# Local attention blocks: scores over two PSUM banks, three tensors in one bank, and a new order of the engines' work

**Profile.** One profiled execution on the slowest core, in us unless ns is written; L12 is line 12 of the kernel. 1 busy time (PEld: TensorE's weight loads), 2 busy tenths in 40 slices (PEclk: granted clock), 3 DMA queues, 4 the chain that ended last, 5 costly groups with the idle time before them and its releaser, 6 DMA issues.

```text
span 1169.0 us, 35260 instructions; the slowest of 8 cores (1157.2 to 1169.0 us)
## 1 busy us (share of the span) xinstructions
PE 1058.2 (91%) x14466; PEld 620.4 (53%) x14466; DVE 854.9 (73%) x1486; ACT 875.1 (75%) x2234; POOL 607.3 (52%) x504
## 2 busy tenths in 40 slices
PE   6797799999999899986896999999999999957797
PEld 2532256666666566664442466566665666643354
DVE  5572589888898798872654888988889889735361
ACT  4575479999999789984273798999999998944443
POOL 3020477777767866651022777677777676520020
PEclk9999899999999999996798999999999999969776
DMA  6942201020203000000322020202011100010010
GB/s 171 260 157 91 91 8 70 21 73 3 92 3 100 2 20 3 3 3 1 89 92 90 2 74 3 92 3 67 28 35 59 32 4 3 3 39 1 16 45 5
DMA packets 28528, 56.97 MB, mean 49 GB/s; under 512 B 4188, under 2 KB 20554, under 8 KB 24528
## 3 DMA queue, kind: packets, MB, share of 16 engines
q1 hardware_dynamic: 27336, 47.83, 13.7%
q10 hardware_dynamic: 1032, 6.88, 1.7%
HBM read 46.00 MB, written 8.59 MB: 47 GB/s over the span
## 4 chain that ended last, share of the span: by engine, by line
PE 52%; DVE 8%; ACT 4%; issue 2%; DMA 1%; SPq 0%; DVEq 0%; ACTq 0%; POOL 0%
PE ps L482 9%; PE ps L527 9%; PE ps L516 5%; PE ps L543 5%; PE ps L488 2%; PE ps L583 2%; PE ps L577 2%; PE ps L570 2%; PE ps L497 2%; PE ps L561 1%; PE ps L557 1%; DVE ssq L823 1%; DVE rb L817 1%; DMA qs<-latent_query_pieces 1%; PE ps L2056 1%
## 5 line engine op out<-in xcount | busy, mean ns | idle before, releaser
L413 POOL TENSOR_TENSOR ra<-ra,rb 128x1024 f32<-128x1024 f32 x96 | 226.7, 2361 | 105.5 <-DVE rb L817 105.5
L527 PE MATMUL ps<-wvo,z 128*32 128x512 f32 x1536 | 212.9, 604 | 2.9 <-ACT vs L659 2.9
L482 PE MATMUL ps<-wq,z 128*128 128x512 f32 x384 | 184.6, 604 | 9.8 <-DVE rb L817 5.2
L424 POOL TENSOR_TENSOR qkr<-ra,inv 128x1024 f32<-128x1024 f32 x96 | 182.9, 1905 | 13.8 <-ACT inv L673 1.1
L680 ACT ACTIVATE pr<-ps,neg 128x64 f32<-128x64 f32 x768 | 168.4, 346 | 4.0 <-DVE neg L792 4.0
L809 DVE TENSOR_TENSOR ra<-ps,rope 128x1024 f32<-128x1024 f32 x96 | 117.0, 1219 | 70.8 <-ACT sq L651 70.8
L659 ACT ACTIVATE vs<-ps 128x512 f32<-128x512 f32 x192 | 113.0, 589 | 57.0 <-PE ps L527 56.6
L817 DVE TENSOR_TENSOR rb<-ps,rope 128x1024 f32<-128x1024 f32 x96 | 116.4, 1213 | 0.0
L823 DVE TENSOR_REDUCE ssq<-sq 128x16 f32<-128x1024 f32 x96 | 116.0, 1208 | 0.0
L516 PEld LDWEIGHTS ps<-kt,qt 64*32 64x32 f32 x6144 | 90.7, 107 | 47.1 <-ACT ps L687 30.5
L651 ACT ACTIVATE sq<-ps 128x1024 f32<-128x1024 f32 x96 | 98.0, 1021 | 20.3 <-PE ps L482 20.0
(11 more groups left out here) (318 smaller groups left out, 1982.7 us busy)
## 6 DMA issues: line engine op xcount, KB each, us to landing
wvo<-wvo_scratch SPq DMA_DIRECT2D x12, 1024.0 KB, 5.0
wq<-in_L_ffn_Wqkv SPq DMA_DIRECT2D x12, 1024.0 KB, 5.6
wvo_scratch<-pt ACTq DMA_DIRECT2D x6, 1024.0 KB, 9.4
w<-in_L_ffn_W SPq DMA_DIRECT2D x12, 341.0 KB
pt<-in_L_ffn_Wqkv SPq DMA_DIRECT2D x6, 512.0 KB, 8.9
pt<-in_L_ffn_Wo SPq DMA_DIRECT2D x6, 512.0 KB, 10.5
w<-in_L_ffn_W SPq DMA_DIRECT2D x12, 128.0 KB
ks<-norm_key_pieces SPq DMA_DIRECT2D x9, 96.0 KB
```

Of the source, the lines that this page charges most:

```text
L413: pool.tensor_tensor(ra[:, m % 2, :, :], ra[:, m % 2, :, :], rb[:, :, :], ALU.add).then_inc(sum_done.sem, 1)
L424: pool.tensor_tensor(qkr[:, m % 2, :, :].rearrange("p s (h c) -> p (s h) c", c=HD), ra[:, m % 2, :, :].rearrange("p s (h c) -> p (s h) c", ...
L482: pe.matmul(PJ[:, qk, :], z[:, tile_cols(n)], wq[l % 2][:, at:at + 512], start=True, stop=True).then_inc(pj_ready.sem, 1)
L527: last = pe.matmul(VP[32 * j:32 * j + 32, :], z[:, w * WIN:w * WIN + WIN], wvo[l % 2][:, j, :], start=True, stop=True)
```

**Starting point.**

- Median of 3 runs: 1168.84 us (1167.72 to 1169.02)
- Profiled execution, span of the slowest core: 1169.0 us (all cores 1157.2 to 1169.0)
- PE (matmul) busy: 1058.2 us, 91%, 14466 instructions
- DVE (VectorE) busy: 854.9 us, 73%
- ACT (ScalarE) busy: 875.1 us, 75%
- POOL (GpSimd) busy: 607.3 us, 52%
- Chain that ended last, by engine: PE 52%, DVE 8%, ACT 4%

**Computes.**

```python
def attn_layer(x, Wqkv, qs, ksc, Wo):
    q, k, v = jnp.split(x @ Wqkv, 3, -1)          # then by heads
    q, k = l2norm(q) * qs, l2norm(k) * ksc
    q = q * cos * scale + rotate_half(q) * sin * scale
    k = k * cos / scale + rotate_half(k) * sin / scale
    # windows of 32 rows, each sees itself and the one before: 64 keys
    sim = einsum('bhwie,bhwje->bhwij', bq, bk2) * 8.0
    attn = softmax(where(mask, -max, sim), -1)
    return einsum('bhwij,bhwje->bhwie', attn, bv2) @ Wo
def ffn_layer(x, g, bln, W1, b1, W2, b2):
    a, gate = jnp.split(layernorm(x) @ W1 + b1, 2, -1)
    return a * gelu(gate) @ W2 + b2
# x = attn_layer(shift_tokens(x)) + x; x = ffn_layer(shift_tokens(x)) + x
```

**Patch.** The scores of an item take two banks, 3 and 4, one for each half of the 64-row halves in which the heads' channels lie, with 256 columns used in each. In `score` the two row halves of one column strip now come one behind the other, so that an item's products go over eight array tiles of 64x32 instead of four; the heads are put on the strips in another order, and the order of `wvo`'s columns is made to fit where it is built. Transposed queries, transposed keys and the feed-forward values share bank 2. The orders of all five engines in the steady part are written anew, as rounds of one tile with two yields each; for odd items VectorE does the crossed rotation ahead of the straight one. The number of instructions per item stays the same, but for the first band, which takes two matmuls instead of one. Cut to its core:

```diff
-    N_STEPS = STEPS + 9
-    TABLE_PARTS, TABLE_STEPS = 3, (1, 3, 5)
-    PJ, TQ, TK, SB, VP, PO, FB = ps[:, 0:2, :], ps[:, 2, :], ps[:, 3, :], ps[:, 4, :], ps[:, 5, :], ps[:, 6, :], ps[:, 7, :]
+    ROUNDS = TILES + 5
+    N_STEPS = 2 * ROUNDS
+    TABLE_PARTS = 3
+    PJ, TQ, TK, SB, VP, PO, FB = ps[:, 0:2, :], ps[:, 2, :], ps[:, 2, :], ps[:, 3:5, 0:TB * KEYS], ps[:, 5, :], ps[:, 6, :], ps[:, 7, :]
     FF_WIDE, FF_ROW, FF_VAR = FB[:, 0:3 * P].rearrange("p (j c) -> p j c", j=3), FB[:, 3 * P:4 * P], FB[:, 0:P]
     FF_VALUE = TK[:, 0:3 * P].rearrange("p (j c) -> p j c", j=3)
...
         def turn_queries(m):
             pe.wait_ge(qkr_done.sem, qkr_done.at(m + 1))
-            pe.wait_ge(q_kept.sem, q_kept.at(m))
+            n, up = divmod(m, 2)
+            if up == 0:
+                if n - 1 >= 0:
+                    pe.wait_ge(k_kept.sem, k_kept.at(2 * (n - 1) + 2))
+                if 0 <= n - 3 < TILES:
+                    pe.wait_ge(fm_done.sem, fm_done.at(3 * (n - 3) + 3))
+            else:
+                pe.wait_ge(k_kept.sem, k_kept.at(2 * n + 1))
             for j in range(4):
                 last = pe.transpose(TQ[:, j * P:j * P + P], qkr[:, m % 2, 0, j * P:j * P + P], core.ident[:, :])
             last.then_inc(tq_ready.sem, 1)
 
         def turn_keys(m):
             pe.wait_ge(qkr_done.sem, qkr_done.at(m + 1))
-            pe.wait_ge(k_kept.sem, k_kept.at(m))
-            if m % 2 == 0 and 0 <= m - 6 < STEPS:
-                pe.wait_ge(fm_done.sem, fm_done.at(3 * ((m - 6) // 2) + 3))
+            n, up = divmod(m, 2)
+            if up == 0:
+                pe.wait_ge(q_kept.sem, q_kept.at(2 * n + 1))
+            else:
+                pe.wait_ge(q_kept.sem, q_kept.at(2 * n + 2))
             for j in range(4):
                 last = pe.transpose(TK[:, j * P:j * P + P], qkr[:, m % 2, 1, j * P:j * P + P], core.ident[:, :])
             last.then_inc(tk_ready.sem, 1)
...
             if m == 0:
                 pe.wait_ge(tables_done.sem, tables_done.at(OWN_TABLES))
-                pe.matmul(SB.rearrange("p (i c) -> p i c", i=2), core.ident16[:, :], band[:, None, :].to_broadcast([P, 2, TB * KEYS]),
-                          start=True, stop=False, skip_group_check=True)
+                for e in range(2):
+                    pe.matmul(SB[:, e, :], core.ident16[:, :], band[:, :], start=True, stop=False, skip_group_check=True)
             else:
                 pe.wait_ge(band_set.sem, band_set.at(m))
             pe.wait_ge(q_kept.sem, q_kept.at(m + 1))
             pe.wait_ge(k_kept.sem, k_kept.at(m + 1))
-            for i in range(2):
-                for w in range(TB):
-                    for j in range(4):
-                        p, e = divmod(j, 2)
+            for w in range(TB):
+                for j in range(4):
+                    p, i = divmod(j, 2)
+                    for e in range(2):
                         rows = slice(64 * e, 64 * e + 64)
-                        at = (i * TB + w) * KEYS
-                        last = pe.matmul(SB[32 * j:32 * j + 32, at:at + KEYS], qt[rows, m % 2, (2 * i + p) * TB + w, :],
-                                         kt[rows, 4 * up + 2 * i + p, t * P + w * WIN:t * P + w * WIN + KEYS], start=False, stop=i == 1 and w == TB - 1, skip_group_check=True)
+                        c = 2 * (i ^ e) + p
+                        last = pe.matmul(SB[32 * j:32 * j + 32, e, w * KEYS:w * KEYS + KEYS], qt[rows, m % 2, c * TB + w, :],
+                                         kt[rows, 4 * up + c, t * P + w * WIN:t * P + w * WIN + KEYS], start=False, stop=w == TB - 1, skip_group_check=True)
             last.then_inc(s_ready.sem, 1)
...
-            pe.wait_ge(k_kept.sem, k_kept.at(min(2 * n + 6, STEPS)))
+            pe.wait_ge(k_kept.sem, k_kept.at(min(2 * (n + 2) + 2, STEPS)))
...
     def tensor(pe):
...
+        pe.wait_ge(cleared.sem, cleared.at(1))
+        pe.wait_ge(l_z.sem, l_z.at(2))
+        for r in range(ROUNDS):
+            if (n := tile(r, 2)) is not None:
+                values(4 * n + 2)
+            if (n := tile(r, 2)) is not None:
+                turn_keys(2 * n + 1)
+            if (n := tile(r, 1)) is not None:
+                project(2 * n + 1, 0)
+                project(2 * n + 1, 1)
+            if (n := tile(r, 4)) is not None:
+                gate(n)
+            if (n := tile(r, 4)) is not None:
+                value(n)
+            if (n := tile(r, 3)) is not None:
+                weigh_values(2 * n)
+            if (n := tile(r, 2)) is not None:
+                values(4 * n + 3)
+            if (n := tile(r, 3)) is not None:
+                weigh_values(2 * n + 1)
+            if (n := tile(r, 2)) is not None:
+                score(2 * n + 1)
+            if (n := tile(r, 4)) is not None:
+                project_out(n)
+            yield
+            if (n := tile(r, 1)) is not None:
+                turn_queries(2 * n)
+            if (n := tile(r, 1)) is not None:
+                values(4 * n)
+            if (n := tile(r, 1)) is not None:
+                turn_keys(2 * n)
+            if (n := tile(r, 3)) is not None:
+                turn_out(n)
+            if (n := tile(r, 0)) is not None:
+                project(2 * n, 0)
+                project(2 * n, 1)
+            if (n := tile(r, 3)) is not None:
+                centre(n)
+            if (n := tile(r, 1)) is not None:
+                score(2 * n)
+            if (n := tile(r, 1)) is not None:
+                values(4 * n + 1)
+            if (n := tile(r, 3)) is not None:
+                variance(n)
+            if (n := tile(r, 1)) is not None:
+                turn_queries(2 * n + 1)
             yield
...
-            dve.tensor_tensor(ra[:, m % 2, :, :].rearrange("p s (h c) -> p s h c", c=HD), both, table, ALU.mult)
+            last = dve.tensor_tensor(ra[:, m % 2, :, :].rearrange("p s (h c) -> p s h c", c=HD), both, table, ALU.mult)
+            if m % 2 == 1:
+                last.then_inc(rope_done.sem, 1)
...
         def rotate_crossed(m):
             l, t = divmod(m // 2, TB)
+            dve.wait_ge(sq_done.sem, sq_done.at(m + 1))
             if m:
                 dve.wait_ge(sum_done.sem, sum_done.at(m))
             swapped = PJ.rearrange("p s (h e c) -> p s h e c", h=8, e=2)[:, :, :, ::-1, :]
             table = rope[l % 2][:, 1, t, :].rearrange("p (s e c) -> p s e c", s=2, e=2)[:, :, None, :, :].to_broadcast([P, 2, 8, 2, HD // 2])
-            dve.tensor_tensor(rb[:, :, :].rearrange("p s (h e c) -> p s h e c", h=8, e=2), swapped, table, ALU.mult).then_inc(rope_done.sem, 1)
+            last = dve.tensor_tensor(rb[:, :, :].rearrange("p s (h e c) -> p s h e c", h=8, e=2), swapped, table, ALU.mult)
+            if m % 2 == 0:
+                last.then_inc(rope_done.sem, 1)
...
     def scalar(act):
+        for r in range(ROUNDS):
+            if (n := tile(r, 2)) is not None:
+                keep_values(4 * n + 3)
+            if (n := tile(r, 3)) is not None:
+                keep_out(n)
+            if (n := tile(r, 1)) is not None:
+                log_of_sums(2 * n + 1)
+            if (n := tile(r, 1)) is not None:
+                keep_queries(2 * n)
+            if (n := tile(r, 1)) is not None:
+                inverse_norms(2 * n + 1)
+            if (n := tile(r, 2)) is not None:
+                exponentials(2 * n + 1)
+            if (n := tile(r, 1)) is not None:
+                set_band(2 * n)
+            if (n := tile(r, 1)) is not None:
+                keep_values(4 * n)
+            if (n := tile(r, 0)) is not None:
+                square(2 * n)
+            if (n := tile(r, 3)) is not None:
+                ff_square(n)
+            if (n := tile(r, 1)) is not None:
+                keep_values(4 * n + 1)
+            yield
+            if (n := tile(r, 3)) is not None:
+                ff_log(n)
+            if (n := tile(r, 1)) is not None:
+                keep_queries(2 * n + 1)
+            if (n := tile(r, 3)) is not None:
+                ff_inverse(n)
+            if (n := tile(r, 1)) is not None:
+                exponentials(2 * n)
+            if (n := tile(r, 3)) is not None:
+                scaled(n)
+            if (n := tile(r, 1)) is not None:
+                keep_values(4 * n + 2)
+            if (n := tile(r, 0)) is not None:
+                log_of_sums(2 * n)
+            if (n := tile(r, 0)) is not None:
+                square(2 * n + 1)
+            if (n := tile(r, 0)) is not None:
+                inverse_norms(2 * n)
+            if (n := tile(r, 3)) is not None:
+                act.preload_act_table(ACT.Gelu)
+                gelu(n)
+                act.preload_act_table_set("natural_log_exp_and_others")
+            if (n := tile(r, 1)) is not None:
+                set_band(2 * n + 1)
             yield
...
     def vector(dve):
...
+        for r in range(ROUNDS):
+            if (n := tile(r, 2)) is not None:
+                reciprocals(2 * n + 1)
```

(160 more changed lines are left out.)

**Predicted.** TensorE, busy in all 16.21 us of a local-block tile, was taken as the bound. Of 0.96 us a tile saved at the scores, 0.65 us was counted over 45 tiles: 29 us, so 1140 us, range 1115 to 1172.

**Outcome.** The edit cost 3.8% of the run time.

The changed kernel takes 1213.72 us (1212.35 to 1213.84, 4 runs) where the kernel before takes 1168.93 us (1167.72 to 1169.42): ratio 1.0385, 95% interval 1.037 to 1.0401, 45 us slower. The profiled execution has a span of 1211.9 us. In some executions of every kernel one die runs at a lower granted clock and takes longer; times and ratios here are of the others, and periods are read on cores of a die that is not slowed.

A forecast was written before the change was run, and what follows sets the result against it.

The forecast's parts named there:

- must still fit between two scores: Local blocks: with scores single buffered, maximum, exponentials and band must fit between two scores; ScalarE's 14.82 us against a 15.25 us tile.
- The saving at the scores: An item's scores on TensorE fall from 1.03 to about 0.55 us: 0.48 us an item, 0.96 us a tile.
- Halving the time: Eight array tiles with 8 matmuls each, side by side, take half of 1.03 us plus a little for starting 128 instructions.
- one tile less than 46: Of some 46 steady tiles the forecast counted 45, at 0.65 us each: 29 us; first and last steps keep their length.
- TensorE set the pace: In the local blocks TensorE is busy in all of a tile's 16.21 us; VectorE has 14.38, ScalarE 14.82.
- The shared bank: One bank for queries, keys and feed-forward values adds two handshakes per item, but a value product stands between them.
- The waits of the projections: Projections already waited 9.8 us in all, mostly for the rotations; a faster TensorE meets those waits sooner.
- The way that the prediction named for the slower side: Instruction issue holds the eight score streams; shared bank or rotations hold TensorE 0.4 us a tile: 1187 us; slower 0.19.

**Why the prediction was wrong.**

The forecast was 1140 us (range 1115 to 1172), faster with a chance of 0.74; the kernel takes 1213.72 us against 1168.93.

**The cause.** ScalarE writes the mask (the band) for the odd item's scores behind the square of a projection, the table load for Gelu, Gelu and the load back, and TensorE stands idle 1.33 us a tile for it, 58.2 us in all on the profiled core. The period of a tile is 17.14 us where it was 16.21. With the band alone moved ahead of both table loads the kernel took 0.9949 of the time before (0.9926 to 0.9972), and with it moved ahead of the load back alone 0.9921 (0.9894 to 0.9948), with a period of 15.73 us and no idle time. So some 54 us of the changed kernel's time (1.0385 less 0.9921, of 1168.93) hang on where one instruction of 0.6 us stands.

**The step that failed.** The prediction said that maximum, exponentials and band "must still fit between two scores" and then counted only sums: ScalarE's 14.82 us of work fit in 15.25. The sum does fit; ScalarE is 86% busy in the slow period (14.79 of 17.14). What the prediction put at nothing is the wait for the band, that is, what stands in front of it in an engine that works in order. From the end of the odd projection the diff puts there, with durations of the kernel before: square 1.02, inverse norm 0.31, load 1.28, Gelu 0.88, load 1.28 and the band about 0.6, together 5.4 us. TensorE has gate and value products in that time (0.66 and 0.76 us from start to start in its timeline of before), a weighing (0.89), a value product (0.98) and the second weighing to its end (1.08), less the 0.16 us by which the gate product starts ahead of the projection's end: 4.2 us, an estimate, as the order in that timeline is another. The difference, an estimate of 1.2 us, is close to the wait of 1.33 us that the changed kernel's trace shows. And it comes back in each tile. TensorE too works in order, and the odd projection ends 11.72 us after the scores of the odd item before it have started (250.29 to 262.01); the 5.4 us of ScalarE's chain come on top, which together is the period of 17.1 us.

The Trainium skill, page "ScalarE: Activation LUTs", section "What ACT_TABLE_LOAD costs", gives about 1283 ns for a load of a set, and a drain of some 1380 ns beside it. This case's trace agrees with the first (1.28 us). The second doesn't show here: the load starts 0.01 us after the activation ahead of it ends (246.14 and 246.15), and Gelu starts 1.30 us after the load's start (247.45), so the measured 1.3 us is what a switch costs in this kernel.

**The saving at the scores was mis-sized.** Forecast were 0.48 us an item, measured 0.24: from 1.03 to 0.79 us. With four array tiles at a time and nothing else changed, the scores took 0.92 us and the kernel 1.0501 of the time before, not 1.0385. So eight tiles at a time bring about 0.13 us an item, and the other 0.11 were there already without them. Halving the time assumed that nothing but the streams limits it; the 64 weight loads of an item alone span 0.70 us, more than the 0.55 us forecast for loads and products together. Whether the loads are what sets the 0.79 us was not tried. The Trainium skill, page "TensorE: Matmul & The Clock Gate", section "Part 3: Packing small matmuls — row/col tiling", puts some 4 ns on each further tile of a pack; with each of the 64 products counted as one more tile, they would start in 0.26 us, an estimate. This case's trace, whose products also load new weights each time, shows 0.79 us.

**The ends gave a part back.** With the band moved ahead of the load back alone the wait is gone, and 0.48 us a tile over 46 tiles would be 22 us; the measured ratio of 0.9921 is 9 us. From the first projection to the last feed-forward product, core 5 of that kernel took 416.0 us against 422.7 in the first block, and 411.5 against 415.9 in the second, 11.1 us less in both. The 20 periods in the middle of each block, from the fifth scores on, gave 15.3 us in both, less than the 19 of a steady saving, since single tiles of either kernel take longer than the others. From the fourth-last scores of a block to the last ones it took 25.5 us against 22.5 in each, and from the first projection to the first scores it took 18.0 and 19.7 us against 17.3 and 15.5. The prediction took one tile less than 46 for all of this.

**What held.** TensorE set the pace before: its 16.21 us were full, and with the band in time the period fell by twice what an item's scores saved, to 15.73. The shared bank for queries, keys and feed-forward values gave TensorE no wait in these periods. The waits of the projections rose from 9.8 to 11.6 us in all. The way that the prediction named for the slower side was that nothing is gained at the scores and that the shared bank or the rotations hold TensorE for 0.4 us a tile. That was not what happened: the scores got shorter, and it was the band that held TensorE, for 1.33 us a tile. So the prediction's 1187 us for this way, 27 too low, stood for another mechanism.

**What to carry to other kernels.**

In a pipeline of engines that work in order, a sum of busy time says only that an order may exist. For each single-buffered hand-over take the chain from its last release on the other engine, add up what the new order puts ahead of it, table loads included, and compare that with what the waiting engine has to do meanwhile. A write that depends on nothing but an earlier step of its own engine can stand anywhere behind that step: put it early enough for the engine that waits for it, here ahead of the load back, but not so early that it delays something else. Places that look alike in the sums differed here by 4.6% of the kernel's time.

**What the runs showed of the hardware.**

- 64 products of 64x32 tiles, 64 columns each, take 0.70 us of weight loads (0.79 us to the next product) when they go over eight array tiles, and 0.92 us to the next product over four: a gain of 0.13 us for twice the tiles, not half the time.
- With the same number of array tiles at work, scores into two banks by row half took 0.92 us, and in the kernel before, into one bank with row halves on different column strips, 1.03 us. The two kernels also differ in the order of the heads, so that the bank is the reason wasn't tried by itself.
- The table load took 1.28 us and the next activation started 1.30 us after its start; two of them a tile cost TensorE nothing where the band was written ahead of the second one.
- A tile's order can be better by being later: the band between Gelu and the load back gave a period of 15.73 us, ahead of both loads 15.91, as Gelu's result then came 0.6 us later. The ratios of the whole kernels, 0.9921 and 0.9949, are too close to tell apart by their intervals.
